# Linear attention with products for the token sums, causal row maxima carried by DMA, and extra products in cross attention

### What is the reference?

```python
q, k = sigmoid(q), sigmoid(k)                                   # (b, heads, 512, 8)
sink_incoming   = 1 / sum((q + EPS) * (k.sum(2) + EPS), -1)
source_outgoing = 1 / sum((k + EPS) * (q.sum(2) + EPS), -1)
k_so_sum = (k * source_outgoing[..., None]).sum(2)
q_si_sum = (q * sink_incoming[..., None]).sum(2)
conserved_sink   = sum((q + EPS) * (k_so_sum + EPS), -1) + EPS
conserved_source = clip(sum((k + EPS) * (q_si_sum + EPS), -1) + EPS, -1, 1)
v_comp = v * softmax(conserved_source, -1)[..., None] * n
out = (q * sink_incoming[..., None]) @ (k^T @ v_comp) * sigmoid(conserved_sink)[..., None]
...
# causal attention
p = softmax(where(causal, q @ k^T * scale, -inf)); out = p @ v
```

### Which lines change?

Linear attention: q and k are projected once, with channels on the partitions; TensorE transposes their sigmoids to token-major, and the token sums are products of these with the denominators; both sigmoids at the end are one exponential each; the projections of the context and the int8 scales of the first feed-forward's weights move behind the linear attention. Causal attention: the negated maxima are transposed into 12 rows, and GpSimd's DMA queue copies them into three more rows of the stacked q, against rows of ones in the stacked k, so that the product of 51 rows subtracts them; the mask of both diagonal blocks of a unit is one product; the second pass lags by 11 units. Cross attention: products that nothing reads stand ahead of and between its steps. Some GpSimd work is reordered.

```diff
+    put("pickrows", np.stack([o == j, np.where(j < 63, o == 64 + j, o < 64), np.where(j > 0, o == j, o >= 64), o == 64 + j], axis=1))
+    put("corner", np.where(np.stack([c > j, np.where(j < 63, c > j, True), np.where(j > 0, j > c, True), j > c], axis=1), NEG, 0.0))
...
+ROWS2 = ROWS1 + 3
-LAG = 9
+LAG = 11
...
@@ sync: before the stacked loads of QS and KS
-                    sp.wait_ge(sem("wT_psum"), 4)
+                    sp.wait_ge(sem("ks_ones"), 1)
...
@@ GpSimd
+            pool.wait_ge(sem("xb_ready"), 3 * B)
+            pool.wait_ge(sem("wT_psum"), 4)
+            step(nc.gpsimd.memset(KUall[1][32:HALF, :].bitcast(F32), ONES_PAIR))
+            nc.gpsimd.memset(KUall[1][HALF + 32:P, :].bitcast(F32), ONES_PAIR).then_inc(sem("ks_ones"), 1)
+            pool.wait_ge(sem("ks_ones"), 1)
             for g in range(QUADS):
                 split_maxima(g)
+                b, r = g // (H // QUAD), 2 * (g % (H // QUAD))
+                pool.wait_ge(sem("negmT_ready"), g + 1)
+                for u in range(2):
+                    pool.dma_start(QS[HALF * u + ROWS1:HALF * u + ROWS2, r:r + 2, b * S:(b + 1) * S],
+                                   NSTA[6 * u:6 * u + 6, g % 2, :]).then_inc(sem(f"ns_rows{g % 2}"), 16)
...
@@ ScalarE
+            act.wait_ge(sem("eps_set"), 1)
+            nc.scalar.activation(spare[:, :], eps1[:, :], ACT.Sigmoid)
             act.wait_ge(sem("cols_loaded"), 16)
+            for b in range(B):
+                sl = slice(b * S, (b + 1) * S)
+                for a, (dst, bias) in enumerate(((QT, C[:, 0:1]), (KT, C[:, 1:2]))):
+                    act.wait_ge(sem("fqk_psum"), 2 * b + a + 1)
+                    nc.scalar.activation(dst[:, sl], bank(2 * b + a), ACT.Sigmoid, bias=bias,
+                                         accum_out=fsum[:, b, 1 - a:2 - a]).then_inc(sem("fqk_ready"), 1)
+            nc.scalar.activation(spare[:, :], eps1[:, :], ACT.Exp)
+            for b in range(B):
+                for a, dst in enumerate((QTOK, KTOK)):
+                    act.wait_ge(sem("tok_psum"), 2 * b + a + 1)
+                    nc.scalar.copy(dst[:, b * S:(b + 1) * S], bank(6 + a)).then_inc(sem("tok_ready"), 1)
+            for b in range(B):
+                act.wait_ge(sem("con_clipped"), b + 1)
+                nc.scalar.activation(comp[:, b, :], con_in[:, b, :], ACT.Exp, bias=eps1[:, 0:1]).then_inc(sem("comp_ready"), 1)
+            for b in range(B):
+                act.wait_ge(sem("sink_psum"), b + 1)
+                nc.scalar.activation(fa[:, b, :], ps[:, 2 * b + 1, 0:TB * H], ACT.Exp, bias=neps1[:, 0:1],
+                                     scale=-1.0).then_inc(sem("alloc_ready"), 1)
...
-                        act.wait_ge(sem("sT_psum"), UNITS * (g - 1))
-                    nc.scalar.copy(NST[:, g % 2, :], bank(7).bitcast(BF16)[:, 0:S]).then_inc(sem("negmT_ready"), 1)
+                        act.wait_ge(sem(f"ns_rows{g % 2}"), 32 * (g // 2))
+                    nc.scalar.copy(NSTA[:, g % 2, :], bank(7).bitcast(BF16)[0:3 * QUAD, 0:S]).then_inc(sem("negmT_ready"), 1)
...
@@ VectorE
+            def with_head(dst, src):
+                return nc.vector.scalar_tensor_tensor(dst, src, 1e-6, k("head16"), ALU.add, ALU.mult)
+            dve.wait_ge(sem("consts0_loaded"), 16)
+            for b in range(B):
                 sl = slice(b * S, (b + 1) * S)
+                dve.wait_ge(sem("fqk_ready"), 2 * b + 1)
                 nc.vector.tensor_scalar(QE[:, sl], QT[:, sl], 1e-6, None, ALU.add)
+                dve.wait_ge(sem("fqk_ready"), 2 * b + 2)
                 for a in range(2):
+                    last = with_head(wden[:, b, a, :], fsum[:, b, a:a + 1].to_broadcast([P, H]))
+                nc.vector.tensor_scalar(KE[:, sl], KT[:, sl], 1e-6, None, ALU.add).then_inc(sem("wden_ready"), 1)
+            for b in range(B):
+                for a in range(2):
+                    dve.wait_ge(sem("den_psum"), 2 * b + a + 1)
+                    nc.vector.reciprocal(den[:, b, a, :], ps[:, 2 * b + a, 0:TB * H]).then_inc(sem("den_ready"), 1)
+                if b == 0:
+                    dve.wait_ge(sem("vb_loaded"), 16)
+                dve.wait_ge(sem("fv_psum"), b + 1)
+                nc.vector.tensor_tensor(split(VTOK[:, b * S:(b + 1) * S], D), split(bank(4 + b), D),
+                                        row("qkv_b")[:, 2 * D:QKV_W].unsqueeze(1).to_broadcast([P, TB, D]), ALU.add).then_inc(sem("v_biased"), 1)
+                dve.wait_ge(sem("qsi_psum"), b + 1)
+                with_head(wcon[:, b, 1, :], ps[:, 2 * b, P:P + H]).then_inc(sem("wsource_ready"), 1)
+                dve.wait_ge(sem("kso_psum"), b + 1)
+                with_head(wcon[:, b, 0, :], ps[:, 2 * b + 1, P:P + H]).then_inc(sem("wsink_ready"), 1)
+            for b in range(B):
+                dve.wait_ge(sem("source_psum"), b + 1)
+                nc.vector.tensor_scalar(con_in[:, b, :], ps[:, 6 + b, 0:TB * H], 1.0 - 1e-6, -1.0 - 1e-6, ALU.min, ALU.max
+                                        ).then_inc(sem("con_clipped"), 1)
             for b in range(B):
                 dve.wait_ge(sem("comp_ready"), b + 1)
+                dve.wait_ge(sem("v_biased"), b + 1)
+                v = split(VTOK[:, b * S:(b + 1) * S], HD)
+                nc.vector.tensor_reduce(compsum[:, b, :], comp[:, b, :].rearrange("p (t h) -> p h t", h=H), AX.X, ALU.add)
+                nc.vector.tensor_tensor(v, v, heads(comp[:, b, :]), ALU.mult).then_inc(sem("vcomp_ready"), 1)
+            for b in range(B):
+                dve.wait_ge(sem("kv_psum"), b + 1)
+                nc.vector.scalar_tensor_tensor(kvm[:, b, :], ps[:, 4 + b, 0:D], float(S), k("headblk"), ALU.mult, ALU.mult
+                                               ).then_inc(sem("kvm_ready"), 1)
+                dve.wait_ge(sem("alloc_ready"), b + 1)
+                step(nc.vector.scalar_tensor_tensor(fa[:, b, :], fa[:, b, :], 1.0, ps[:, 2 * b, 0:TB * H], ALU.add, ALU.mult))
+                step(nc.vector.tensor_tensor(split(fa[:, b, :], H), split(fa[:, b, :], H),
+                                             ps[:, 4 + b, D:D + H].unsqueeze(1).to_broadcast([P, TB, H]), ALU.mult))
+                step(nc.vector.reciprocal(fa[:, b, :], fa[:, b, :]))
+            for b in range(B):
+                dve.wait_ge(sem("fo_psum"), b + 1)
+                nc.vector.tensor_tensor(ATT[:, b * TB:(b + 1) * TB, :].rearrange("p t (h d) -> p (t h) d", d=HD),
+                                        split(bank(6 + b), HD), heads(fa[:, b, :]), ALU.mult).then_inc(sem("att_ready"), TB)
+            layer_norm(0, attn_residual(0, 0))
...
@@ VectorE, gone (each for both batches)
-                nc.vector.tensor_tensor(QKV[:, t, :], ps[:, 4 + t % 4, 0:3 * D], row("qkv_b"), ALU.add).then_inc(sem("qkv_biased"), 1)
-            for b in range(B):
-                dve.wait_ge(sem("den_psum"), b + 1)
-                step(nc.vector.reciprocal(den[:, b, :, :], ps[:, b, 0:2 * TB * H].rearrange("p (a c) -> p a c", a=2)))
-                dve.wait_ge(sem("fqk_tok"), b + 1)
-                for a, (lo, d, product) in enumerate(((D, 1, ATT), (0, 0, RES))):
-                    last = nc.vector.tensor_tensor(product[:, batch(b), :].rearrange("p t (h d) -> p t h d", d=HD),
-                                                   QKV[:, batch(b), lo:lo + D].rearrange("p t (h d) -> p t h d", d=HD),
-                                                   split(den[:, b, d, :], H).unsqueeze(3).to_broadcast([P, TB, H, HD]), ALU.mult)
-                step(last)
-                for a, product in enumerate((ATT, RES)):
-                    last = nc.vector.tensor_reduce(tilesum[:, b, a, :], product[:, batch(b), :].rearrange("p t c -> p c t"),
-                                                   AX.X, ALU.add)
-                last.then_inc(sem("tilesum_ready"), 1)
...
@@ TensorE
+            def keep_warm(dst, times):
+                for _ in range(times):
+                    mm(split(dst, P), identB[:, :], identB[:, :].unsqueeze(1).to_broadcast([P, 4, P]), start=True, stop=True)
...
+                keep_warm(bank(3), 14)
                 transpose_x(l, 0)
+                keep_warm(bank(3), 3)
                 queries(l, n, 0)
+                keep_warm(bank(3), 2)
                 pe.wait_ge(sem("kb_ready"), n + 1)
                 pe.wait_ge(sem("vb_ready"), B * (n + 1))
+                pe.wait_ge(sem("masks_ready"), n + 1)
                 pe.wait_ge(sem("rep_ready"), 1)
                 transpose_x(l, 1)
                 scores(0)
                 queries(l, n, 1)
+                keep_warm(bank(7), 2)
                 scores(1)
                 transpose_maxima(0)
+                keep_warm(bank(0), 3)
                 scores_by_key(0)
                 transpose_maxima(1)
+                keep_warm(bank(4), 3)
                 scores_by_key(1)
                 weigh(0)
                 spread_sums(0)
                 weigh(1)
                 project_out(l, 0)
+                keep_warm(bank(6), 2)
```

(166 more changed lines are left out.)

126 lines of the change are left out of this document (26 added, 100 removed).

### Where does the old version spend its time?

One profiled execution on the slowest core, in us unless ns is written; L12 is line 12 of the kernel. 1 busy time (PEld: TensorE's weight loads), 2 busy tenths in 40 slices (PEclk: granted clock), 3 DMA queues, 4 the chain that ended last, 5 costly groups with the idle time before them and its releaser, 6 DMA issues.

```text
span 291.9 us, 5210 instructions
## 1 busy us (share of the span) xinstructions
PE 194.4 (67%) x2112; PEld 123.9 (42%) x2114; DVE 185.5 (64%) x452; ACT 121.2 (42%) x182; POOL 67.8 (23%) x106
## 2 busy tenths in 40 slices
PE   3993985687746143844999999998873868304560
PEld 1492984353633041422555455544443435202340
DVE  0399286654587898467847686765126353698894
ACT  0530221427045603530346665667753244116652
POOL 7139553500730264101101110111003200230003
PEclk9985559589975755885579999999998699955555
DMA  7990000000000000679770000000000000000002
GB/s 189 382 222 12 2 1 0 0 2 2 0 0 1 4 0 0 213 142 246 165 102 2 2 2 2 1 2 2 2 3 0 0 2 2 0 0 1 0 0 72
DMA packets 11735, 13.02 MB, mean 45 GB/s; under 512 B 1088, under 2 KB 10816, under 8 KB 11712
## 3 DMA queue, kind: packets, MB, share of 16 engines
q1 hardware_dynamic: 11712, 12.70, 17.7%
HBM read 9.03 MB, written 3.67 MB: 44 GB/s over the span
## 4 chain that ended last, share of the span: by engine, by line
PE 43%; DVE 35%; ACT 7%; DMA 5%; issue 4%; POOL 3%; SPq 1%; another core or an unknown queue 0%; POOLq 0%; DVEq 0%; ACTq 0%
PE ps L1383 7%; DVE negm L973 3%; DMA KU<-bounceK 3%; ACT X L527 3%; PE ps L1358 3%; PE ps L1225 2%; PE ps L1111 2%; PE ps L1097 2%; PE ps L1065 2%; POOL rstd L453 2%; DVE negm L975 2%; PE ps L1316 2%; PE ps L1362 2%; PE ps L1329 2%; DVE stats L710 2%
## 5 line engine op out<-in xcount | busy, mean ns | idle before, releaser
L453 POOL TENSOR_TENSOR rstd<-varp,half 128x4 f32<-128x4 f32 x12 | 12.2, 1019 | 82.5 <-DVE varp L718 82.5
L657 ACT ACTIVATE HH<-ps 128x1024 f32<-128x1024 f32 x20 | 20.5, 1026 | 16.4 <-PE ps L1316 16.4
L1329 PE MATMUL ps<-KU,QS 48*128 48x512 bf16 (+3 forms) x128 | 20.8, 347 | 8.2 <-DMA KU<-bounceK 8.0
L657 ACT ACTIVATE KU<-ps 128x1024 f32<-128x1024 f32 x20 | 20.3, 1026 | 12.8 <-PE ps L1316 12.8
L973 DVE TENSOR_REDUCE negm<-ps 128x2 f32<-128x1024 f32 x16 | 18.9, 1219 | 6.4 <-PE ps L1316 6.4
L1358 PE MATMUL ps<-QS,KU 48*128 48x512 bf16 (+3 forms) x128 | 20.3, 313 | 3.7 <-DVE negm L973 2.5
L527 ACT ACTIVATE X<-RES,nbias,rstd 128x128 f32<-128x128 f32 x24 | 9.9, 481 | 27.9 <-POOL nbias L456 27.9
L1362 PE MATMUL ps<-NST,pickB 64*128 64x512 bf16 (+3 forms) x128 | 20.0, 312 | 0.0
L1097 PE MATMUL ps<-K,X 128*128 128x128 f32 x32 | 8.3, 411 | 17.4 <-ACT X L527 16.6
L509 POOL CAST NS<-negm 128x16 bf16<-128x16 f32 x8 | 1.6, 199 | 76.5 <-issue 52.2
L975 DVE TENSOR_REDUCE negm<-ps 128x2 f32<-128x768 f32 x16 | 15.2, 951 | 3.2 <-PE ps L1316 3.2
(11 more groups left out here) (246 smaller groups left out, 501.1 us busy)
## 6 DMA issues: line engine op xcount, KB each, us to landing
QS<-bounceQ SPq DMA_DIRECT2D x4, 288.0 KB, 6.0
KU<-bounceK SPq DMA_DIRECT2D x4, 288.0 KB, 7.2
K<-in_consts SPq DMA_DIRECT2D x1, 964.0 KB, 12.8
W<-in_wT SPq DMA_DIRECT2D x1, 832.0 KB, 9.0
bounceQ<-scratch SPq DMA_DIRECT2D x2, 384.0 KB, 5.7
bounceK<-scratch SPq DMA_DIRECT2D x2, 384.0 KB, 6.0
R<-in_rows SPq DMA_DIRECT2D x1, 704.0 KB, 10.3
XTQ<-in_xT SPq DMA_DIRECT2D x1, 512.0 KB, 3.5
```

What stands on the lines that cost most here:

```text
L453: power = nc.gpsimd.tensor_tensor(rstd[:, sl], varp[:, sl], half[:, sl], ALU.pow)
L657: nc.scalar.activation(probabilities(m), banks(place2(m)).rearrange("p a b -> p (a b)"), ACT.Exp, scale=SCALE).then_inc(sem("aexp_ready"), 1)
L1329: mm(s[:, u, at:at + P * (i + 1)], QS[rows, pair, tile(t0 + i)], KS[rows, pair, t0 * P:(t0 + i + 1) * P], start=True, stop=True)
```

### What were the times without the change?

| what | value |
|---|---|
| time, median of 3 runs | 291.64 us (290.97 to 296.81) |
| the profiled execution, its own time | 293.7 us |
| its span | 291.9 us |
| PE busy | 194.4 us (67%) |
| DVE busy | 185.5 us (64%) |
| ACT busy | 121.2 us (42%) |
| POOL busy | 67.8 us (23%) |
| mean granted TensorE clock | 0.779 of full speed |

### What was predicted before the run?

The prediction took two serial stretches to carry the forecast: linear attention, with engines taking turns, and causal attention, paced by TensorE. 16 - 1 + 5 + 3 = 23 us off 291.6 gave about 268 us, range 259 to 278.

### What happened to the run time?

Faster: a run takes 4.1% less time than it did.

The changed kernel takes 280.57 us (median of 4; 279.11 to 284.77) beside 292.41 us for the kernel before (median of 4; 290.97 to 296.81). The ratio is 0.959, with a 95% interval of 0.949 to 0.970: faster by about 4%.

A forecast was written before the change was run, and what follows sets the result against it.

The forecast's parts named there:

- 16 us from the linear attention: Linear attention, first product to last VectorE step: chain of 40.6 us cut to about three fifths, 25 us, gaining 16.
- 1 us given back behind it: Norm behind the linear attention: the context projections and int8 scales moved there return 1 us of the gain.
- 5 from the causal attention: Causal attention: net gain of 5 us, from 8 us of shorter quads less 2 and up to 1.
- 3 from the cross attentions: Both cross attentions: unread products in idle time ahead keep the clock up, 1.5 us for each stage.
- 1.5 us to the first cross attention: First cross attention: its share of the gain from unread products keeping the granted clock up, 1.5 us.
- 8 from shorter quads: Causal attention: a quad falls from 9.55 to about 8.2 us, 1.35 over some six quads, 8 us.
- 2 for the second pass lagging by two more units: Causal attention: the longer lag leaves two units of less overlap, costing 2 us.
- up to 1 for the fill with ones: Ahead of the causal attention: the fill with ones may hold the stacked loads up to 1 us.
- The second cross attention: Second cross attention: unread products in the idle time ahead keep the clock up, gaining 1.5 us.
- The strongest way to the other side: Causal attention: maxima reach q's rows 3 us beyond the slack, eight quads lose 24 us, 292 or above; slower: 0.02.

### Why was the prediction wrong?

The prediction was 268 us within 259 to 278, by 16 us from the linear attention, 1 us given back behind it, 5 from the causal attention and 3 from the cross attentions. Measured were 280.57 us. The direction was right; 11.9 us came of 23. Of the 11.1 us that are missing, 7.2 are the linear attention's, 3.5 the first cross attention's with the norm ahead of it, and 0.5 the causal attention's with the loads ahead of it; the second cross attention gave 0.1 more than forecast.

**The main cause of the measured gain** is the linear attention: its last VectorE step ends at 36.9 us instead of 45.65. The change took work from VectorE, 26.2 us in this stretch before and 11.6 after, and the engines no longer take turns. With this part alone in the kernel before the step ended at 36.1, and 6.2 us of that were left at the second norm. The second part is the causal attention, 82.3 us before and 77.0 after.

**The step that failed: the linear attention would shrink from 40.6 to 25 us, a gain of 16.** It shrank to 31.9, a gain of 8.8. I had read the old stretch as engines taking turns and scaled it to three fifths, without adding up what TensorE alone would need, nor at which clock: it was busy for 33.7 of the old 40.6 us. The new chain is TensorE nearly alone, busy for 30.9 of 31.9 us, and the granted clock falls from 1.00 to 0.50 at 18.2 us, after products of 16 columns and transposes, and returns only at 35.2 us. With four unread products of 384 columns behind each group of small ones the clock stayed at 1.00 throughout, and the stretch ended at 35.06 us in spite of 7.8 us of added work. Without that work it would have ended near 27.3, so the low clock costs some 9 us, an estimate: 9.6 from those rows, and 8.5 as half of the 17.1 us spent at half the clock. Either covers the whole miss of this term. In two further executions of the same linear attention, with 13.6 and 20.5 us at the low clock, it ended at 34.9 and 38.7 us. The profile before could have warned me: its clock was low for even longer, from 19.7 to 43.6 us, and its 32 small products of 6.86 us stood in that stretch. There the other engines held the chain for part of the time; now TensorE is the chain, and each slow product counts.

By the Trainium skill ("TensorE: Matmul & The Clock Gate", section "What's actually happening"), the clock is at 2.4 GHz when the engine has lately been busy and at 1.2 GHz when it has not. By that rule this stretch should have stayed at 2.4 GHz, as the profile's busy time is 4.00 of 4.00 us in each window; the trace differs, and it decides. The two levels of the page agree with the rows, 1.00 and 0.50.

**The second step that failed: only 1 us would return behind the linear attention, and unread products would bring 1.5 us to the first cross attention.** Instead the stage with the first norm and the first cross attention grew by 3.0 us. The int8 scales of the feed-forward's weights, once done while VectorE waited, now stood ahead of the keys and values that TensorE needed; TensorE was idle for 3.66 us and came back at half the clock. With nothing but the scales moved behind these steps the stage took 32.2 us instead of 37.1. Without the unread products it took 37.0, so they brought nothing here.

**The causal attention, right in its sum and partly by luck.** I expected 5 us net, as 8 from shorter quads less 2 for the second pass lagging by two more units and up to 1 for the fill with ones ahead of the stacked loads. The stage gained 5.3 us, and the fill held the loads, in the stage before, by about half a microsecond. Both terms inside were too large. From the end of the first quad to that of the eighth the kernel gained 6.0 us and not 8: a quad takes 8.66 us and not 8.2, for 9.55 before. TensorE's busy time fell by 1.41 us, as forecast, but the chain through a quad passes between TensorE and VectorE and keeps 1.15 us of hand-overs. Up to the end of the first quad it lost 0.8 us and not 2; how much of this is the longer lag was not measured by itself.

**The second cross attention, nearly right:** 1.6 us for 1.5 forecast of the unread products alone; without them it was 1.2 us longer, and 0.4 came otherwise.

**The strongest way to the other side did not happen:** that the maxima would reach the rows of q 3 us too late in each quad and cost 24 us. The maxima's rows landed 1.9 us after their issue, and held TensorE for 1.1 us in all. The Trainium skill ("DMA: Bandwidth & Descriptors", "Anatomy of one DMA — SWDGE (gpsimd) path") puts a small DMA of this queue at about 2.0 us; the trace agrees with its 1.9 us, but for copies issued beside the stacked loads, 5.2 us at most here and 6.5 in the kernel without unread products in the cross attentions.

### What carries over to other kernels?

Where a change makes a stretch a pure chain of TensorE products, price them at both clocks, and read the granted clock of the old stretch: small products ran here at half the clock with TensorE busy all the time. When a stretch ahead gets shorter, work that was free in its waits becomes work on the chain: put it behind whatever the next engine needs. And take the gain of a pipelined loop from its chain, not from the busy time of its busiest engine.

### What was not expected of the hardware?

The granted clock fell to 0.50 while TensorE was busy for 4.00 of every 4.00 us, at 17.1 to 19.7 us in five of the traces, and at 22.3 and 24.0 us in the two with two wide unread products behind each group of small ones; only with four did it stay at 1.00. Added, useless work took no time: with 48 products more, 7.8 us of work, the stretch ended at 35.06 us, within the 34.9 to 38.7 us of three executions without them. When the clock falls and returns differs from one execution to the next, and the end of this stretch moved with it by up to 3.9 us.
